# Batch 0 of a causal 16-head stage prepared inside the single-head attention stage before it

**Profile.** The page is one execution under the profiler, slowest core; times in us unless marked ns, Lnnn a source line. Parts: engine busy times, 40 slices in busy tenths (PEclk is TensorE's granted clock), DMA queues, the critical chain, the costliest instruction groups (busy, mean ns, idle before and its releaser), DMA issues. The chain is left out here.

```text
span 2036.2 us, 31965 instructions
## 1 busy us (share of the span) xinstructions
PE 1780.2 (87%) x10404; PEld 1116.1 (55%) x10404; DVE 1299.7 (64%) x3494; ACT 838.8 (41%) x1713; POOL 749.5 (37%) x959
## 2 busy tenths in 40 slices
PE   3899999998899999998898747888888888299997
PEld 2333333333378888887787623444444444287775
DVE  2777777777555656565777636776666674256665
ACT  1376766676722222223433313545555444112211
POOL 2222323322124434444222145444455321135556
PEclk8799999997799999999999967999999998589998
DMA  7633445532110000000111164333443330400000
GB/s 148 138 96 74 99 115 127 126 88 63 43 34 1 0 0 0 1 1 22 37 53 52 45 124 98 84 73 83 96 107 83 68 66 3 129 9 19 16 18 24
DMA packets 91291, 125.40 MB, mean 62 GB/s; under 512 B 13704, under 2 KB 45840, under 8 KB 91152
## 3 DMA queue, kind: packets, MB, share of 16 engines
q1 hardware_dynamic: 85008, 121.52, 24.9%
q0 software_dynamic: 6144, 2.12, 0.6%
HBM read 80.53 MB, written 42.99 MB: 61 GB/s over the span
## 5 line engine op out<-in xcount | busy, mean ns | idle before, releaser
L575 DVE TENSOR_REDUCE A_nm<-banks 128x2 f32<-128x1024 f32 x256 | 310.1, 1223 | 142.3 <-PE banks L382 142.2
L720 ACT ACTIVATE A_PT<-banks 128x512 f32<-128x512 f32 x512 | 277.9, 595 | 167.7 <-PE banks L394 164.7
L571 DVE CUSTOM_DVE_ANT_0 banks<-banks,D_mask_s 128x128 f32<-128x128 f32 (+3 forms) x512 | 240.0, 516 | 159.2 <-PE banks L382 158.2
L720 ACT ACTIVATE D_PT<-banks 128x512 f32<-128x512 f32 (+1 forms) x384 | 181.1, 523 | 220.3 <-PE banks L402 218.6
L103 PE MATMUL banks<-B_w_hi,B_x_hi 128*128 128x512 f32 x512 | 203.6, 398 | 1.4 <-DVE A_o_tmp L604 1.4
L103 PE MATMUL banks<-B_w_lo,B_x_hi 128*128 128x512 f32 x512 | 201.3, 393 | 0.0
L103 PE MATMUL banks<-B_w_hi,B_x_lo 128*128 128x512 f32 x512 | 201.2, 393 | 0.0
L1312 DVE SCALAR_TENSOR_TENSOR all_X<-banks,B_gates,all_X 128x256 f32 (+1 forms) x160 | 76.9, 480 | 135.7 <-PE banks L103 134.5
L1461 POOL TENSOR_TENSOR B_acc_b<-B_acc_b,B_scaled 128x256 f32<-128x256 f32 x160 | 119.5, 747 | 112.8 <-ACT B_scaled L1404 104.5
L382 PEld LDWEIGHTS banks<-A_KS,A_QS 48*128 48x128 f32 x512 | 51.3, 196 | 198.4 <-issue 149.3
L382 PE MATMUL banks<-A_KS,A_QS 48*128 48x512 f32 x512 | 135.1, 524 | 24.9 <-DMA A_KS<-A_scratch_k 20.4
(11 more groups left out here) (299 smaller groups left out, 3864.1 us busy)
## 6 DMA issues: line engine op xcount, KB each, us to landing
A_QS<-A_scratch_q SPq DMA_DIRECT2D x32, 256.0 KB, 3.8
A_KS<-A_scratch_k SPq DMA_DIRECT2D x32, 256.0 KB, 6.5
D_QS<-D_scratch_q SPq DMA_DIRECT2D x32, 256.0 KB, 3.9
D_KS<-D_scratch_k SPq DMA_DIRECT2D x32, 256.0 KB, 6.8
all_X<-in_x_dram SPq DMA_DIRECT2D x8, 512.0 KB, 7.4
A_c_t<-in_ctxT_dram SPq DMA_DIRECT2D x8, 512.0 KB, 8.6
A_scratch_q<-A_q_hi SPq DMA_DIRECT2D x16, 256.0 KB
A_scratch_q<-A_q_lo SPq DMA_DIRECT2D x16, 256.0 KB
```

Of the source, the lines that this page charges most:

```text
L571: made = dve.tensor_tensor_reduce(s_ps[:, i % 2, e, 0:n], s_ps[:, i % 2, e, 0:n], mask_s[:, S - n:S], -1.0, BIG, ALU.add, ALU.min, nm[:, G ...
L575: dve.tensor_reduce(nm[:, G % 2, :].rearrange("p (e u) -> p e u", e=2)[:, :, u], s_ps[:, i % 2, :, 0:n], axis=AX.X, op=ALU.max, negate=Tru ...
L720: act.activation(PT[:, 2 * u + e, 0:n], ring[:, bank_of[key], 0:n], ACT.Exp, scale=DH ** -0.5).then_inc(act_took, 1)
```

**Old kernel.**

| what | value |
|---|---|
| median of 3 runs | 2041.46 us (2041.08 to 2050.24) |
| profiled execution, its own time | 2038.06 us |
| its span in the profile | 2036.2 us |
| busy share of the span | PE 87%, VectorE 64%, ScalarE 41%, GpSimd 37% |
| mean granted TensorE clock | 0.919 of full |

**Computes.**

```python
x = x + tanh(g_xattn[0]) * L0_xattn(layernorm(x), ctx)      # stage A: 16 heads
x = x + tanh(g_ffn[0])   * L0_ffn(layernorm(x))             # stage B: 16 experts, top 6
x = x + tanh(g_xattn[1]) * L1_xattn(layernorm(x), ctx, mask)   # stage C: one head of 256
x = x + tanh(g_ffn[1])   * L1_ffn(layernorm(x))             # stages D and E

def L1_ffn(x):                                    # D: causal self-attention, 16 heads of 16
    q_in = k_in = rope(x); v_in = x
    q, k, v = q_in @ Wq.T + bq, k_in @ Wk.T + bk, v_in @ Wv.T + bv
    attn = softmax(where(causal, q @ k.T * scale, -inf))
    x1 = layer_norm(x + (attn @ v) @ Wo.T + bo, ln1_w, ln1_b)
    # E: 8 experts, top 2, on x1, then a second layer norm
```

**Modification.** D is built with C, in C's block, and its programs are generators that stop at marked points. At chosen half tiles of C each engine takes the next piece of D: tables and the q and k weights, the norm and rotation of batches 0 and 1, the transposes and q and k projections of batch 0, its stacks, and in C's last batch the eight score units of group 0 with their maxima. After the barrier D loads the v and output weights, runs group 1's units with the remaining tasks between them (values, batch 1, the output bias), and goes on as before. D's pieces in C use one bank of their own, which C's values give up (one bank for values in place of two), and the two banks of C's finished projections; the first eight score units share one buffer in place of two. The store to `x_mid` waits for the one before it, and D's norm waits for it. Buffers lie elsewhere.

```diff
-def mha_phase(nc, shared, prefix, ins, layer1, zones):
+def mha_phase(nc, shared, prefix, ins, layer1, zones, ahead=None):
...
@@ -238,8 +260,17 @@
     TRANSPOSED = ["xT0", "xT1"]
     CONTEXT = ["cT0", "cT1"] if layer1 else []
     OUT = ["oT0", "oT1", "op0", "op1"] if layer1 else []
-    FIRST = [(n, 0) for n in TRANSPOSED + CONTEXT + ["q0", "k0", "q1", "k1", "V0", "V1"] + (["bo"] if layer1 else [])] + [(n, 1) for n in TRANSPOSED]
-    AMID = {1: ("q0", 1, 0), 2: ("q0", 1, 1), 4: ("k0", 1, 0), 5: ("k0", 1, 1)}
+
+
+    if layer1:
+        FIRST = [(n, 0) for n in TRANSPOSED + ["q0", "k0", "q1", "k1"]]
+        MID = {0: [("cT0", 0, 0)], 1: [("cT1", 0, 0)], 2: [("V0", 0, 0), ("V0", 0, 1)], 3: [("V1", 0, 0), ("V1", 0, 1)], 4: [("xT0", 1, 0), ("xT1", 1, 0)],
+               5: [("q0", 1, 0), ("q0", 1, 1)], 6: [("k0", 1, 0), ("k0", 1, 1)], 7: [("bo", 0, 0)]}
+    else:
+        FIRST = [(n, 0) for n in TRANSPOSED + ["q0", "k0", "q1", "k1", "V0", "V1"]] + [(n, 1) for n in TRANSPOSED]
+        MID = {1: [("q0", 1, 0)], 2: [("q0", 1, 1)], 4: [("k0", 1, 0)], 5: [("k0", 1, 1)]}
+    MIDDLE = [task for u in range(STEPS) for task in MID.get(u, ())]
+    LONE = FIRST + [("m", 0)] if layer1 else []
     TAIL = [("av", GROUPS - 1, i) for i, at in enumerate(AV_STEP) if at >= STEPS]
     LAST = [("OT", GROUPS - 1)] + [(n, NB - 1) for n in OUT]
 
@@ -248,9 +279,12 @@
...
@@ -264,10 +298,10 @@
                 yield (n, b), i, COUNT[n]
 
 
-    bank_of, before, number, order, held = {}, {}, {}, [], [None] * RING
+    bank_of, before, number, order, held = {}, {}, {}, [], [None] * (RING + 1)
     for key, i, count in ring_order():
         if i == 0:
-            free = [j for j in range(RING) if held[j] is None or held[j] in number]
...
@@ -293,6 +327,10 @@
 
     def xtile(b, t):
         return X[:, TB * b + t, :]
+
+    def buffer(i):
+
+        return 0 if layer1 and i < STEPS else i % 2
 
...
@@ -323,31 +361,36 @@
-            if n == "q" and layer1:
-                for dst, src in ((bias["q"][:], ins["bq"]), (bias["k"][:], ins["bk"]), (bv[:], ins["bv"]), (bo[:], ins["bo"].partition_broadcast(P)),
-                                 (ln_w[:], ins["ln_w"].partition_broadcast(P)), (ln_b[:], ins["ln_b"].partition_broadcast(P))):
-                    sp.dma_start(dst, src).then_inc(small_in, 16)
-        if not layer1:
+            for n in "qk":
+                sp.dma_start(w[n][:], ins["w" + n].rearrange("(c p) n -> p c n", p=P)).then_inc(w_in, 16)
+                sp.dma_start(bias[n][:], ins["b" + n]).then_inc(w_in, 16)
+            sp.wait_ge(mask_made, 8)
+            for m in (identh, mask_k):
+                sp.dma_start(m[HALF:P], m[0:HALF]).then_inc(mask_in, 16)
+            yield "tables"
+        else:
+            load_x(0)
+            for n in "qkv":
+                sp.dma_start(w[n][:], ins["w" + n].rearrange("(c p) n -> p c n", p=P)).then_inc(w_in, 16)
+                if n == "q":
+                    load_ctx(0)
             load_x(1)
             load_ctx(1)
             shared["load_gates"](sp)
-        else:
-            sp.wait_ge(mask_made, 8)
-            for m in (identh, mask_k):
-                sp.dma_start(m[HALF:P], m[0:HALF]).then_inc(mask_in, 16)
         store_half(0, 0)
         store_half(0, 1)
         load_half(0, 0)
         load_half(0, 1)
+        if layer1:
+            yield "block"
+            for n in "vo":
+                sp.dma_start(w[n][:], ins["w" + n].rearrange("(c p) n -> p c n", p=P)).then_inc(small_in, 16)
+            for dst, src in ((bv[:], ins["bv"]), (bo[:], ins["bo"].partition_broadcast(P)),
+                             (ln_w[:], ins["ln_w"].partition_broadcast(P)), (ln_b[:], ins["ln_b"].partition_broadcast(P))):
+                sp.dma_start(dst, src).then_inc(small_in, 16)
         store_half(1, 0)
...
@@ -376,10 +419,14 @@
             n = P * (t + 1) if layer1 else S
             if u == 0:
                 pe.wait_ge(stack_in[g // 2], 128 * (b + 1))
-            if i >= 2:
+            if layer1 and i == 0:
+                pe.wait_ge(*ahead["misc_free"])
+            elif layer1 and i <= STEPS:
+                pe.wait_ge(max_done, i)
+            elif i >= 2:
                 pe.wait_ge(max_done, i - 1)
             for e in range(2):
-                made = pe.matmul(s_ps[:, i % 2, e, 0:n], QS[b % 2][rows(e, KS_ROWS), NPAIR * g + pr, t * P:(t + 1) * P],
+                made = pe.matmul(s_ps[:, buffer(i), e, 0:n], QS[b % 2][rows(e, KS_ROWS), NPAIR * g + pr, t * P:(t + 1) * P],
                                  KS[b % 2][rows(e, KS_ROWS), NPAIR * g + pr, 0:n], start=True, stop=True)
             made.then_inc(s_ready, 1)
...
@@ -497,21 +544,34 @@
 
         if not layer1:
             pe.wait_ge(shared["ident_ready"], 1)
-        pe.wait_ge(w_in, 16 * len(names))
+        pe.wait_ge(w_in, 64 if layer1 else 48)
         for name, b in FIRST:
             for piece in range(COUNT[name]):
                 run(name, b, piece)
-        pe.wait_ge(consts, 1)
-        if layer1:
-            pe.wait_ge(mask_in, 32)
+            if layer1:
+                yield name, b
+        if not layer1:
+            pe.wait_ge(consts, 1)
         for u in range(STEPS):
             scores(0, u)
-            if u in AMID:
-                run(*AMID[u])
+            if layer1:
+                yield "scores", u
+            else:
+                for task in MID.get(u, ()):
+                    run(*task)
+        if layer1:
+            run_m(0)
+            yield "block"
+            pe.wait_ge(small_in, 96)
+            pe.wait_ge(mask_in, 32)
+            pe.wait_ge(consts, 1)
         for u in range(STEPS):
-            if u == 2:
+            if u == 2 and not layer1:
                 run_m(0)
             scores(1, u)
+            if layer1:
+                for task in MID.get(u, ()):
+                    run(*task)
         for G in range(GROUPS):
...
@@ -540,6 +602,8 @@
 
         def norm_apply(b):
             dve.wait_ge(rstd_ready, b + 1)
+            if layer1 and b < 2:
+                dve.wait_ge(*ahead["x_stored"](b))
             if not layer1 and b:
...
@@ -632,30 +696,42 @@
         def set_ones():
             dve.memset(KS[0][:].bitcast(F32), 1.0).then_inc(ones_set, 1)
 
-        if not layer1:
-            set_ones()
-        norm_stats(0)
-        dve.memset(av, 0.0)
-        dve.memset(V[:, :, :, :, DH:], 1.0).then_inc(consts, 1)
-        norm_apply(0)
         if layer1:
-            dve.wait_ge(tables_in, 32)
-            rotate_odd(0)
+            for b in range(2):
+                norm_stats(b)
+                yield "stats", b
+                norm_apply(b)
+                yield "norm", b
+                dve.wait_ge(tables_in, 32)
+                rotate_odd(b)
+                yield "rope", b
+            dve.wait_ge(mask_made, 8)
+            for u in range(STEPS):
+                maxima(0, u)
+                if u < STEPS - 1:
+                    yield "maxima", u
+            split_m(0)
+            yield "block"
+            dve.memset(V[:, :, :, :, DH:], 1.0).then_inc(consts, 1)
             dve.wait_ge(small_in, 96)
             dve.tensor_copy(bvw[:], bv[:].unsqueeze(2).to_broadcast([P, KC, P])).then_inc(bo_ready, 1)
-        norm_stats(1)
+        else:
+            set_ones()
+            norm_stats(0)
+            dve.memset(av, 0.0)
+            dve.memset(V[:, :, :, :, DH:], 1.0).then_inc(consts, 1)
+            norm_apply(0)
+            norm_stats(1)
+            norm_apply(1)
+            for u in range(STEPS):
+                maxima(0, u)
+            split_m(0)
+        for u in range(STEPS):
+            maxima(1, u)
+        split_m(1)
         if layer1:
-            set_ones()
-        norm_apply(1)
-        if layer1:
-            rotate_odd(1)
             ready(dve, ("bo", 0))
             dve.tensor_tensor(bo2[:], ring[:, bank_of[("bo", 0)], 0:D], bo[:], ALU.add).then_inc(dve_took, 1)
-            dve.wait_ge(mask_made, 8)
-        for G in range(2):
-            for u in range(STEPS):
-                maxima(G, u)
-            split_m(G)
         for G in range(GROUPS):
             b, g = divmod(G, NG)
...
@@ -847,23 +928,40 @@
         pool.wait_ge(half_set, 1)
         if layer1:
             set_masks()
-        rstd_of(0)
-        if layer1:
+            yield "masks"
+            set_ones(0)
+            yield "ones"
+            rstd_of(0)
+            yield "norm", 0
             pool.wait_ge(tables_in, 32)
             rotate_even(0)
-        rstd_of(1)
-        for h in range(2):
-            for n in "qk":
-                split(n, 0, h)
-        if layer1:
+            yield "rope", 0
+            for h in range(2):
+                for n in "qk":
+                    split(n, 0, h)
+                    yield n, h
+            rstd_of(1)
+            yield "norm", 1
             rotate_even(1)
-        set_ones(1)
-        split("q", 1, 0)
-        split("k", 1, 0)
-        bounce_out(0)
-        if layer1:
```

(210 more changed lines are left out.)

2 lines of the change are left out of this document (removed).

**Forecast.** The prediction took a hand-over, not an engine's work, as the bound: 45 us leave it, 24 us are given back, 21 us saved, giving 2020 us. It predicted 2019 us, range 2003 to 2032.

**Outcome.** Run time went up by 0.63%.

| what | before | after |
|---|---|---|
| median of 13 runs (lowest to highest) | 2043.6 us (2031.17 to 2057.71) | 2058.42 us (2045.49 to 2065.93) |
| ratio after to before | | 1.0063, 95% interval 1.0038 to 1.0087 |
| profiled execution's own time, its span | 2038.06, 2036.2 us | 2058.05, 2055.9 us |
| C: first exponential to last store of X | 959.94 to 1162.72, 202.8 us | 964.04 to 1216.94, 252.9 us |
| hand-over: last store of X to D's first transposed scores | 76.1 us | 1216.94 to 1251.44, 34.5 us |

The changed kernel is slower, by 0.63% or about 13 us by the ratio; the two medians differ by 14.8 us. The hand-over lost 41.6 us, but C grew by 50.1 us, so that 8.5 us more are spent between C's start and D's first group. The two profiled executions differ by more, 19.7 us: C began 4.1 us later, behind stages whose work is not changed, and some 7 us came later, in D and E.

A forecast was written before the change was run, and what follows sets the result against it.

The forecast's parts named there:

- 45 us leaving the hand-over: Between the single-head and causal stages: 76 us shrink to 31 us, so 45 us leave.
- 24 us given back in the single-head stage: Moved work lengthens the single-head stage: 5 projections, 5 stalls, 7 maxima, 6 stack loads, 1 value bank, sum 24 us.
- The hand-over falls from 76 to 31 us: Between the stages: about 15 us barrier and two weights, about 14 us second group's maxima, 2 us bounce remain.
- The three waits: In the old hand-over: 17.06 us barrier and weights, 16.02 us stack loads, two groups' maxima at about 8.3 us each.
- The queue's hold costs 6 us: Sync queue: stack loads ahead of the last context load, up to 16 us of transfer, 6 us counted.
- Projections cost 5 us: Single-head stage: 5 us given back for projections; with transposes and scores they add about 9 us of PE.
- Norms and rotations stall the stage for 5 us: Single-head stage: most of VectorE's 14 us fits its idle time, but rotations block in-order steps, 5 us of stalls.
- The maxima and the single value bank lengthen the end by 7 and 1 us: Single-head stage's last batch: maxima with scores add about 7 us; the single value bank 1 to 2 us, 1 counted.
- The case against: Single-head stage: moved pieces count in full, 9 PE, 22 VectorE, 16 transfers, 47 us; 2043 us, no change; slower 0.03.
- The forecast of 18 us for the moved engine work: Single-head stage: the give-back apart from the stack loads' 6 us: 5 projections, 5 stalls, 7 maxima, 1 value bank.

**Why the prediction was wrong.**

The forecast was 2019 us, between 2003 and 2032, with 45 us leaving the hand-over and 24 us given back in the single-head stage. The kernel became 0.63% slower.

**The main cause: D's transfers stand ahead of the single-head stage's own context loads in one queue.** C reads a context for each batch. The load for batch 7 used to be issued right behind the store of X. In the changed kernel 8 stores and 16 loads of D's stacks come first; it was issued 21 us behind that store, took 18.9 us to land where 4.4 is usual, and PE waited 23.65 us. The load for batch 3 was held for 16.2 us by a copy that waited for GpSimd's masks, and PE waited 8.92 us for it instead of 2.3. With the batch 7 load put ahead of the stacks the kernel took 2035.24 us, ratio 0.9949 to before; with the mask copies put off too, so that both loads were free, it took 2025.54 us, ratio 0.9903, and the stage was 27.7 us shorter than in the changed kernel, 225.2 against 252.9 us.

The Trainium skill says in DMA: Bandwidth & Descriptors, section "Queues, rings and completion order", that each transfer engine takes the descriptors of a ring (the pieces that one queue gave it) in their order. The traces agree: the same load landed after at most 5.3 us when it stood ahead of the stacks, 15.8 us behind their stores and half of their loads, and 18.9 us behind all.

In the kernel before, the transfers of the stacks began long before PE had to wait for them. Its queue's first store of them, to be set beside the wait that ended at 1215.75 us:

```profile
1187.40 0.62 SPq L310 DMA_DIRECT2D D_scratch_q<-D_q_hi  x1
```

Point by point:

- *The hand-over falls from 76 to 31 us.* Right: 34.5 us, of which 17.14 us are the barrier with the weights, forecast as 15; 41.6 us saved against 45 forecast. The three waits that the prediction said fill the old hand-over come to 50 of its 76 us only; PE was busy for 31 us of it.
- *The queue's hold costs 6 us.* This step failed. The prediction had seen that the stack loads come before the last context load, but sized the hold as up to 16 us, the wait that the old kernel showed for its stacks, and counted 6 of it without giving a reason. That row shows only the end of those transfers, what was left when PE had run out of other work: in the old trace the wait ended at 1215.75 us and the first store of the stacks was issued at 1187.40 us, 28 us earlier. In the changed kernel the load was 40 us behind the store of X (21 us to its issue, 18.9 us to landing), and ScalarE waited 22.2 us for it. The hold by the masks was not in the sum at all. Removing both gave 27.7 us of stage back, where 6 were forecast.
- *Projections cost 5 us.* About right: in the run with both loads freed the batch that holds most of them took 32.6 us against 27.3 before, though D's pieces of VectorE and GpSimd in that batch are in it too.
- *Norms and rotations stall the stage for 5 us.* Somewhat low: in that run the three other batches in which they lie took 1.5, 4.7 and 2.0 us longer, 8.2 us together, and the second rotation, behind the last context's conversion, is not in this. One norm took 3.42 us where the other took 1.43, with GpSimd's split of a context beside it.
- *The maxima and the single value bank lengthen the end by 7 and 1 us.* Near in sum: from the last context's conversion to the last store it took 48.3 us in that run, 39.8 before, so 8.5 us. This stretch holds the second rotation as well, and no run parts the three. The single bank also costs before the end: PE waits 4.5 us for it in all, 2.0 of them in this stretch.
- *The case against: 47 us lost if everything moved counts in full.* The size came nearly true, 50.1 us, but by chance, since the split is another: 28 us of transfers and 22 of engine work, not 16 and 31.

The forecast of 18 us for the moved engine work was thus near its 22.4 us; with the two context loads out of the way the kernel came to 2025.54 us, 19.4 us below the kernel before beside it and inside the range that was given for the change itself. The rows of the four-tile norm in the changed kernel, in batch 3 and in batch 6 (start us, us):

```profile
1055.70 3.42 DVE L610 TENSOR_SCALAR all_X<-all_X,D_mv,D_rstd 128x256 f32<-128x256 f32 x4 [0.16 <-POOL D_rstd L840]
1055.94 2.37 POOL L1947 TENSOR_TENSOR C_c_lo<-C_c_raw,C_c_hi 128x1024 fp32r<-128x1024 f32 x1 [0.28 <-ACT C_c_hi L1884]
...
1146.40 1.42 DVE L610 TENSOR_SCALAR all_X<-all_X,D_mv,D_rstd 128x256 f32<-128x256 f32 x4
```

The first has GpSimd's split of 2.37 us beside it and takes 2.0 us longer. The Trainium skill says in SBUF — State Buffer, section "SBUF: two separate sides", that VectorE, in some kinds of its instructions, and GpSimd share a port pair which one instruction holds alone. These rows agree with that, and the three other runs of the changed program repeat them (3.42 us beside the split, 1.42 or 1.43 without), though no run took the split away.

Not settled: D's loop behind the hand-over, to the last copy of its output, took 487.2 us before, 491.8 after, and 493.4, 494.7 and 485.2 in the three runs with loads moved, which share its code. That is scatter or a small loss; nothing was run to tell.

**What to carry to other kernels.**

Work that is moved into an earlier stage brings its transfers along, and in a queue that issues in program order these delay the stage's own loads: issue what the stage needs next first, and never let a queue that feeds the running stage wait for a table, a mask or a split of the coming one. A wait shown for a transfer in the old trace is not the transfer's length; add up the issue rows, the waits in that queue and the volume ahead, and only then take off the slack. Where a moved piece seems free by busy shares, look for the in-order engine or queue on which it will stand before something urgent.

**What the runs showed of the hardware.**

A load of 512 KB that lands in 4.4 us by the median took 18.9 us behind the stack loads, with the transfer engines full (share 1.08) at 139 GB/s. While PE stood still for the 23.65 us that it waited for this load's context the granted clock fell from 1.00 to 0.50, the lower of its two levels (1.2 and 2.4 GHz), and the first k product after it took 0.77 us, where in six of seven batches of the kernel before it took 0.47.
